# Layer-norm roots computed on VectorE, and expert routing of seven batches inside the last cross-attention batch

## The chip, the cores and the metric

The kernel runs on one core of a Trainium2 chip. The metric is the device time of one execution in microseconds. Each of the core's engines runs a program of its own: PE (TensorE, matrix products and transposes), DVE (VectorE), ACT (ScalarE, functions by table), POOL (GpSimd) and SP (SyncE, which here only issues transfers). They wait for each other by semaphores.

## The reference, cut to what matters

Two decoder layers with a layer norm behind each of six blocks, on x of shape (8, 256, 256): a state-space scan, a recurrent mixer with context, a feed-forward block with quantised weights, causal self-attention, cross-attention to the context, and a mixture of four experts. The change touches the norms from the third block on, and the last two blocks:

```python
def _layernorm(x, axis=-1, eps=1e-05):
    m = jnp.mean(x, axis=axis, keepdims=True)
    v = jnp.var(x, axis=axis, keepdims=True)
    return (x - m) / jnp.sqrt(v + eps)
...
x = _layernorm(x + _L0_ffn_ref(x, ...))
x = _layernorm(x + _L1_attn_ref(x, ...))      # xn = layernorm(x); 16 heads; causal
x = _layernorm(x + _L1_xattn_ref(x, ctx, ...))  # xn = layernorm(x); 16 heads of 64
x = _layernorm(x + _L1_ffn_ref(x, ...))
...
def _L1_ffn_ref(hidden_states, W_router, W1, b1, Wo, bo, ln_gamma, ln_beta):
    logits = x @ W_router                       # 4 experts
    expert_idx = jnp.argmax(logits, axis=-1)
    h = jax.nn.gelu(jnp.einsum('th,ehi->tei', x, W1) + b1, approximate=False)
    intermediate = jnp.einsum('te,tei->ti', onehot, h)
    y = intermediate @ Wo + bo + x
    return _layer_norm(y, ln_gamma, ln_beta)    # eps 1e-12
```

## The kernel before, in words

Tokens are 2048, in 8 batches of 256; a batch is two halves (h) of 128 tokens, one token per partition. The stages follow one another: the scan and the recurrent mixer (0 to about 940 us), the feed-forward block (to about 1070), self-attention (to about 1395), cross-attention (to about 1869), routing, and the experts, called MoE below (from about 1911).

From the feed-forward block on, each stage is written as a body for one batch; `over_batches` runs it for batch 0, for six batches in a loop of three rounds of two, and for batch 7, whose code is written out and may differ (`last`). Banks of the accumulator memory are handed out by a `Plan`: a list of uses in order, each with its bank; a producer waits until the bank's use before has been freed. In both attention stages a batch has eight pairs of heads, p = 0 to 7. For each pair TensorE writes scores (ybank<-x_kT,x_qT), ScalarE takes exponentials (x_e), VectorE normalises them (L1446), TensorE transposes them (cbank<-ident,x_e), ScalarE and VectorE copy them out (x_pt), TensorE multiplies with the values (gbank<-x_pt,x_v). Other work is hung in by place, as "early", "mid" or "late" of pair p: projections for the next batch (tables `X_MID`, `X_LATE`, L497 on), the output product x_out of the batch before (late 1) and its bias, sum and norm (VectorE: `att_bias` late 1, `att_sum` late 2, norm_end late 4). The norm of the next batch's input (a0, x0) starts at early 0 and ends at late 0.

A layer norm has three parts. `norm_start` on VectorE (L1342 to L1351) takes mean and variance and writes variance + eps to lub. `inverse_root` on ScalarE (L775 to L780) does Ln and then Exp with factor -0.5 and gives lrb. `norm_end` on VectorE (L1353 to L1361) waits for it, does one Newton step in three small operations, each waiting for the one before (`link`), and normalises the two halves. Semaphores b_lnu and b_lnr count both ways in the order `norms`. There are 62 such norms: "f", "a0", "a1", "x0", "x1" for each batch, "m0" and "m1" for each of 11 tiles of the MoE. Ln and Exp are in another function table of ScalarE than silu (feed-forward) and gelu (MoE): in the feed-forward block the tables are loaded before (L824) and after (L826) each root, and in the MoE `m_root` (L1018 to L1021) does the same round each root, once between the gelus q = 1 and 2 of the next tile and once between 2 and 3.

Routing follows attention. TensorE transposes all 16 halves (L2164), ScalarE and VectorE copy them (L998, L1587), two groups of four batches get their logits with experts on partitions (L2175), which ScalarE copies (L1002) and TensorE transposes back (L2183). VectorE chooses the expert (L1595 to L1600), TensorE counts ranks (L2189, L2190), VectorE makes destinations (L1606 to L1612), and then `tile_table`, which tells for each tile of 256 places its expert and place. POOL scatters the 16 halves to `moved`, a buffer in device memory sorted by expert (L1724). SP waits for the table, loads the weights of tiles 0 and 1, waits until all 16 scatters have landed, and then issues the rows of tile after tile (L611), each followed by the weights of the tile two further on. Rows go to a ring of four buffers (m_xs), weights to one of four.

In the MoE TensorE transposes the rows of a tile (L2198), does the hidden product (ybank<-m_xT,w) and the output projection (gbank<-w_o,m_hT) behind ScalarE's gelus (L1015); VectorE adds and norms (m0, then m1), and POOL scatters the result to the output.

Of the kernel before, what the change touches and what calls it, by code (L numbers as in the profile page):

```python
# [5 lines left out]
P = 128  # L6
# [3 lines left out]
ALU = mybir.AluOpType  # L10
# [23 lines left out]
MAGIC = 1.5 * 2.0 ** 23  # L34
TINY = 1e-5
# [111 lines left out]
def build_program(nc, dr):  # L147
    ctx = ExitStack()
    with ctx:
# [113 lines left out]
        lrb = sb("lrb", [P, 2])  # L263
# [7 lines left out]
        w_raw = w_1[:, 2:8, :].rearrange("p (a k) n -> p a (k n)", a=3)  # L271

        def work(fn):

            with ExitStack() as region:
# [14 lines left out]
        m_b = work(lambda w: dict(rT=w("m_rT", [P, B, KD, S]), lT=w("m_lT", [P, 2, S]), lg=w("m_lg", [P, 16, NE]),  # L290
                                  oh=w("m_oh", [P, 16, NE]), mx=w("m_mx", [P, 16]), cum=w("m_cum", [P, NE, 17]),
                                  at=w("m_at", [P, 16, NE]), dest=w("m_dest", [P, 16]), desti=w("m_desti", [P, 16], I32),
                                  num=w("m_num", [P, 3, NE]), k256=w("m_k256", [P, B]), gk=w("m_gk", [P, NE, B]),
# [75 lines left out]
        r_lg = sem("r_lg")  # L369
        r_set = sem("r_set")  # L370
        r_lT = sem("r_lT")
# [7 lines left out]
        b_lnu = sem("b_lnu")  # L379
        b_lnr = sem("b_lnr")  # L380
# [98 lines left out]
        def attention_uses(mid, late, sums):  # L479

            body = []
            for p in range(NP):
# [16 lines left out]
        plan_x = Plan(b_full, b_free, plan_a.end, staged(  # L499
# [3 lines left out]
                           {**{p: [(key, 1, 7)] for p, key in X_LATE.items()}, 1: [("out", -1, 7)]},  # L503
                           [(2 * g, g, 6) for g in range(NP // 2)]),
            [("out", B - 1, 7)]))


        steps_of = lambda *body: [(key, b + d) for b in range(B) for key, d in body if 0 <= b + d < B]
        norms = Order(0, steps_of(("f", -1)) + [("f", B - 1), ("a0", 0)] + steps_of(("a0", 1), ("a1", -1))
                      + [("a1", B - 1), ("x0", 0)] + steps_of(("x0", 1), ("x1", -1)) + [("x1", B - 1)]  # L510
                      + [(key, i) for i in range(NT) for key in ("m0", "m1")])
# [113 lines left out]
        def _(act):  # L625
# [185 lines left out]
            def ffn(b, first, last):  # L811
# [11 lines left out]
                if not first:  # L823
                    act.preload_act_table_set("natural_log_exp_and_others")  # L824
                    inverse_root("f", b.near(-1))
                act.preload_act_table_set("silu_and_others")  # L826

            pl, w = plan_f, f_b
            ffn_quantised(Batch(0))
            for h in range(2):  # L830
                ffn_in(Batch(0), h)
            over_batches(act, ffn, own, per=2)
# [3 lines left out]
            inverse_root("f", Batch(B - 1))  # L836
# [70 lines left out]
            def a_body(b, first, last):  # L907
                def beside(when, p):
                    nxt, prev = b.near(1), b.near(-1)
                    if not last:  # L910
                        if (when, p) == ("early", 0):
                            inverse_root("a0", nxt)
# [8 lines left out]
                    if not first:  # L921
                        if (when, p) == ("late", 0):
                            a_sums(prev, 1)
                        if (when, p) == ("late", 3):
                            inverse_root("a1", prev)
# [6 lines left out]
            inverse_root("a0", b0)  # L932
# [5 lines left out]
            over_batches(act, a_body, own, per=20)  # L938
            a_sums(Batch(B - 1), 1)
            inverse_root("a1", Batch(B - 1))  # L940
# [20 lines left out]
            def x_body(b, first, last):  # L961
                def beside(when, p):
                    nxt, prev = b.near(1), b.near(-1)
                    if (when, p) == ("early", 0) and not last:
                        inverse_root("x0", nxt)
# [4 lines left out]
                    if (when, p) == ("late", 3) and not first:  # L970
                        inverse_root("x1", prev)
# [54 lines left out]
            for i in range(NT):  # L1026
# [4 lines left out]
                if i:  # L1031
                    m_root("m0", i - 1)
# [1292 lines left out]
```

## Time and profile before

| | us |
|---|---|
| median of 3 runs (lowest, highest) | 2174.86 (2170.54, 2186.68) |
| the profiled execution | 2175.96 |
| its span (from the first to the last instruction) | 2174.1 |

```profile
PE 1801.1 (83%) x12826; PEld 1094.2 (50%) x12826; DVE 1477.4 (68%) x4272; ACT 1047.1 (48%) x3395; POOL 363.7 (17%) x302
```

The page gives this line first: busy time of each engine, its share of the span, and instructions (PEld is TensorE's loading of weights, beside its products). The busy shares are means over stages with different limits, so the work of reading is done in stretches of the span. All times below are those of the profiled execution, counted from the start of its span. In a row of the timeline stand: start, duration, engine, line of the kernel, operation, out<-in by the names of the program, shape, count, and in brackets the idle time of the engine just before and what ended it.

### The profile page before, as it was taken

Reading aid. Unit: us, or ns where it says so; the run is one execution under the profiler, and the core shown is the slowest. Engines: PE = TensorE matmul, PEld = TensorE weight load, DVE = VectorE, ACT = ScalarE, POOL = GpSimd, SP = SyncE. Lnnn points to the kernel's source line nnn. Section 1 sums busy time; section 2 is a strip of 40 time slices with the busy share of each in tenths; the row PEclk is TensorE's granted clock in tenths of the full one; section 3 lists DMA queues with packets and bytes.
Section 4 is the critical chain, followed back from the end, with each engine's and each line's share of the span. In section 5 each row is a group of like instructions: output and inputs, shape, how many; then the busy total and the mean of one; then the engine's idle time right before and its main releaser. Section 6 shows DMA issues by size and latency. Waiting matters only on the chain.

```text
span 2174.1 us, 43200 instructions
## 1 busy us (share of the span) xinstructions
PE 1801.1 (83%) x12826; PEld 1094.2 (50%) x12826; DVE 1477.4 (68%) x4272; ACT 1047.1 (48%) x3395; POOL 363.7 (17%) x302
## 2 busy tenths in 40 slices
PE   6667999899999967746588889789999999567774
PEld 2113455355445535523355556456666666356663
DVE  5997998799689953478577777636666666414343
ACT  4553565366446621257456556335544445224442
POOL 1660454155225500000000000000000000200101
PEclk9889999899989985568679899899999999779887
DMA  5221121112112210084000000000000000142200
GB/s 187 68 58 40 39 63 34 51 58 63 35 30 58 58 38 31 1 216 85 0 1 2 1 1 0 1 6 6 6 5 5 5 5 0 56 129 76 67 11 7
DMA packets 46517, 87.13 MB, mean 40 GB/s; under 512 B 8206, under 2 KB 24463, under 8 KB 43728
## 3 DMA queue, kind: packets, MB, share of 16 engines
q1 hardware_dynamic: 44592, 81.73, 13.1%
q0 software_dynamic: 1824, 4.21, 0.6%
q8 instruction: 45, 0.74, 0.1%
q14 instruction: 56, 0.46, 0.1%
HBM read 70.15 MB, written 14.46 MB: 39 GB/s over the span
## 4 chain that ended last, share of the span: by engine, by line
PE 62%; DVE 19%; ACT 9%; issue 7%; DMA 1%; POOL 1%; DVEq 1%; SPq 0%; ACTq 0%; POOLq 0%
PE gbank L1741 28%; PE ybank L1826 8%; PE cbank L1801 7%; DVE scan_out L1205 3%; PE cbank L2109 3%; PE ybank L2098 2%; ACT gbank L686 2%; PE cbank L2017 2%; PE cbank L1810 2%; PE ybank L1741 2%; PE ybank L2005 2%; PE gbank L2033 2%; PE cbank L1794 2%; DVE stats L1345 1%; DVE a_e L1446 1%
## 5 line engine op out<-in xcount | busy, mean ns | idle before, releaser
L1712 POOL TENSOR_TENSOR dbx<-um,bc 128x512 f32<-128x512 f32 x256 | 325.1, 1270 | 436.5 <-DVEq L1121 201.8
L1826 PE MATMUL ybank<-scan_out,ident 128*128 128x512 f32 x512 | 304.9, 681 | 41.9 <-DVE scan_out L1213 41.7
L1205 DVE TENSOR_TENSOR_SCAN scan_out<-gbank,dbx 128x260 f32<-128x260 f32 x512 | 326.9, 677 | 3.2 <-POOL dbx L1712 1.4
L686 ACT ACTIVATE gbank<-ee,a_coef 128x256 f32<-128x256 f32 x512 | 244.9, 478 | 69.7 <-DVE scan_out L1205 52.2
L1801 PEld LDWEIGHTS cbank<-gs,a_part 128*128 128x128 bf16 x5120 | 162.7, 98 | 221.0 <-DVE gs L1189 159.9
L1801 PE MATMUL cbank<-gs,a_part 128*128 128x8 f16 x5120 | 200.5, 168 | 29.1 <-DVE gs L1189 26.7
L1724 POOL DMA_INDIRECT moved<-x_row,m_desti x16 | 16.3, 1021 | 1127.4 <-issue 1127.4
L1213 DVE TENSOR_TENSOR scan_out<-scan_out,bc 128x512 f32<-128x512 f32 x256 | 174.7, 682 | 2.3
L701 ACT ACTIVATE s_cur<-cbank 128x16 f32<-128x16 f32 x256 | 47.0, 184 | 212.0 <-PE cbank L1801 212.0
L1741 PE MATMUL gbank<-w_o,m_hT 128*128 128x256 f32 x352 | 101.2, 458 | 55.1 <-ACT m_hT L1015 55.1
L1826 PEld LDWEIGHTS ybank<-scan_out,ident 128*128 128x128 f32 x512 | 79.7, 196 | 111.2 <-DVE scan_out L1213 107.8
L849 ACT ACTIVATE x_e<-ybank,x_nm 128x256 f32<-128x256 f32 x256 | 117.6, 478 | 14.3 <-DVE x_nm L1432 12.2
L1741 PEld LDWEIGHTS gbank<-w_o,m_hT 128*128 128x128 f32 x352 | 82.0, 237 | 74.1 <-ACT m_hT L1015 59.1
L849 ACT ACTIVATE a_e<-ybank,a_nm 128x128 f32<-128x128 f32 (+1 forms) x256 | 103.9, 424 | 7.3 <-DVE a_nm L1432 5.0
L1644 DVE TENSOR_TENSOR resb<-gbank,rows 128x256 f32<-128x256 f32 x22 | 8.3, 420 | 143.1 <-PE gbank L1741 143.1
L1188 DVE TENSOR_TENSOR gsf<-work,s_cur 128x16 f32<-128x16 f32 x256 | 59.4, 232 | 64.7 <-ACT s_cur L701 52.0
L1432 DVE TENSOR_REDUCE x_nm<-ybank 128x2 f32<-128x512 f32 x128 | 82.1, 684 | 23.6 <-PE ybank L2098 23.5
L2017 PE MATMUL cbank<-ident,a_e 128*128 128x128 f32 x384 | 65.7, 315 | 33.4 <-DVE a_e L1446 33.3
L1432 DVE TENSOR_REDUCE a_nm<-ybank 128x1 f32<-128x128 f32 (+1 forms) x256 | 73.4, 349 | 23.5 <-PE ybank L2008 23.5
L1794 PE MATMUL cbank<-pparts,identb 128*128 (+1 forms) x768 | 79.8, 179 | 8.1 <-DVEq L1309 7.3
L1741 PE MATMUL ybank<-m_xT,w 128*128 128x256 f32 x352 | 80.5, 388 | 0.7 <-ACT m_xT L1008 0.7
L1794 PEld LDWEIGHTS cbank<-pparts,identb 128*128 128x128 bf16 x768 | 62.0, 102 | 33.7 <-issue 19.1
(284 smaller groups left out, 3519.8 us busy)
## 6 DMA issues: line engine op xcount, KB each, us to landing
bc<-bcd SPq DMA_DIRECT2D x64, 512.0 KB, 4.8
w<-in_w SPq DMA_DIRECT2D x11, 1024.0 KB, 5.0
moved<-empty SPq DMA_DIRECT2D x1, 8995.0 KB, 45.5
m_xs<-moved SPq DMA_DIRECT2D x11, 257.0 KB, 2.7
xTc<-in_xT SPq DMA_DIRECT2D x4, 512.0 KB, 4.6
ctxT<-in_ctxT SPq DMA_DIRECT2D x1, 2048.0 KB, 13.7
xtk<-in_x_tok SPq DMA_DIRECT2D x4, 512.0 KB, 9.6
x_row<-x2c SPq DMA_DIRECT2D x32, 64.0 KB, 2.1
```

What stands on the lines that cost most here:

```text
L686: act.activation(abar[h][:, :, 1:], btc(ee[:, u % 4, :])[:, 4 * h:4 * h + 4, :], ACT.Identity, scale=a_coef[:, bass.ds(j, 1)], bias=1.0).t ...
L849: ins = act.activation(w["e"][:, n % 4, lo:hi], banks[n % 4][:, lo:hi], ACT.Exp, bias=w["nm"][:, n, h:h + 1], accum_out=w["sm"][:, n, h:h ...
L1205: dve.tensor_tensor_scan(hh[:, u % 2, q].rearrange("p b t -> p (b t)"), abar[h][:, :, :].rearrange("p b t -> p (b t)"), dbx[:, u % 2, q].r ...
L1213: dve.tensor_tensor(btc(hc[:, u % 2, :]), hh[:, u % 2, :, 1:], btc(bc[:, u // 4, 1, :]), ALU.mult).then_inc(hc_ready, 1)
L1432: ins = dve.tensor_reduce(out, scores, AX.X, ALU.max, negate=True)
L1712: pool.tensor_tensor(dbx[:, u % 2, :, 1:], btc(um[:, u % 4, :]), btc(bc[:, u // 4, 0, :]), ALU.mult).then_inc(drive_done, 1)
L1741: ins = pe.matmul(out, lhs, rhs, start=start and q == 0, stop=stop and q == n - 1, skip_group_check=skip)
L1794: pe.matmul(cbank[u % 2][:, 0:16], identb[:, :], pparts[:, bass.ds(j, 1), q, :].rearrange("p o c -> p (o c)"), start=q == 0, stop=False, s ...
L1801: ins = pe.matmul(cbank[u % 2][:, m * B:(m + 1) * B], a_parts[a][:, k, m * P:(m + 1) * P], gs2[:, g, k * B:(k + 1) * B], start=False, stop ...
L1826: pe.matmul(ybank[u % 4][:, :], ident[:, :], hc[:, u % 2, :], start=False, stop=True, skip_group_check=True).then_inc(hc_used, 1)
L2017: ins = pe.transpose(banks[4 + n % 2][:, c], w["e"][:, n % 4, c], ident[:, :])
L2109: ins = pe.transpose(banks[4 + n % 2][:, kt * S + h * P:kt * S + (h + 1) * P], w["e"][:, n % 4, h * S + kt * P:h * S + (kt + 1) * P], iden ...
```

## The change

Roots. `inverse_root` goes from ScalarE with every table load round it, and lub's two semaphores with it. `norm_end` computes the inverse root on VectorE from the bits of lub: a shift right of the integer, a multiply-add with a constant, and three Newton steps of three operations, 11 linked small operations where 3 stood. The count `per` of VectorE's operations in a round of each loop is raised to match.

Routing. Batches 0 to 6 are routed inside the last batch of cross-attention, at the places of a new table; the two groups are batches 0 to 3 and 4 to 6, all on bank 7, which carries no projections there. Batch 7 is routed after attention by a shorter way: its logits are computed with tokens on partitions. POOL scatters after each of now three groups, 8, 6 and 2 halves. VectorE's setup of the routing moves to the start of cross-attention. The buffers of the routing get places of their own.

```diff
+ROOT = float(0x5F3759DF)
...
+        ROUTES = ((0, 8), (8, 14), (14, 16))
+        GROUPS = ((0, 1, 2, 3), (4, 5, 6, 6))
...
+        X_ROUTE = {("mid", 0): ("rt", 0), ("late", 0): ("rt", 1), ("mid", 1): ("rt", 2), ("mid", 2): ("rt", 3), ("late", 2): ("lg", 0),
+                   ("mid", 3): ("bk", 0), ("late", 3): ("rk", 0), ("mid", 4): ("rt", 4), ("late", 4): ("rt", 5), ("late", 5): ("rt", 6),
...
-            def inverse_root(key, b):
-
-                act.wait_ge(b_lnu, norms.place(key, b) + 1)
-                own.did(act.activation(l2b[:, :], lub[:, :], ACT.Ln))
-                own.wait()
-                act.activation(lrb[:, :], l2b[:, :], ACT.Exp, scale=-0.5).then_inc(b_lnr, 1)
...
-            def m_root(key, i):
-                act.preload_act_table_set("natural_log_exp_and_others")
-                inverse_root(key, Batch(i))
-                act.preload_act_table_set("gelu_and_others")
...
-                link(dve.tensor_tensor(l1b[:, :], lrb[:, :], lrb[:, :], ALU.mult))
-                link(dve.scalar_tensor_tensor(l2b[:, :], l1b[:, :], -0.5, lub[:, :], ALU.mult, ALU.mult))
-                link(dve.scalar_tensor_tensor(l1b[:, :], l2b[:, :], 1.5, lrb[:, :], ALU.add, ALU.mult))
...
+                link(dve.tensor_scalar(l2b[:, :].bitcast(I32), lub[:, :].bitcast(I32), 1, None, ALU.logical_shift_right))
+                link(dve.tensor_scalar(l1b[:, :].bitcast(I32), l2b[:, :].bitcast(I32), -1.0, ROOT, ALU.mult, ALU.add))
+                for _ in range(3):
+                    link(dve.tensor_tensor(l2b[:, :], l1b[:, :], l1b[:, :], ALU.mult))
+                    link(dve.scalar_tensor_tensor(l2b[:, :], l2b[:, :], -0.5, lub[:, :], ALU.mult, ALU.mult))
+                    link(dve.scalar_tensor_tensor(l1b[:, :], l2b[:, :], 1.5, l1b[:, :], ALU.add, ALU.mult))
...
+                    if route and last and route[0] == "bk":
+                        route_heads(route[1])
+                    if route and last and route[0] == "rk":
+                        route_ranks(route[1])
...
-            for g in range(2):
-                pool.wait_ge(emptied, 16)
+            pool.wait_ge(emptied, 16)
+            for g, (first, end) in enumerate(ROUTES):
                 pool.wait_ge(r_dest, g + 1)
...
+            pe.wait_ge(x_final, B)
+            for k in range(KD):
+                pe.wait_ge(b_free[k], plan_x.end[k] + 1)
+                for h in range(2):
+                    ins = pe.transpose(banks[k][:, h * P:(h + 1) * P], x_tok[:, 2 * B - 2 + h, k * P:(k + 1) * P], ident[:, :])
+                ins.then_inc(r_xt, 1)
...
+            for h in range(2):
+                ins = product(banks[2][:, h * NE:(h + 1) * NE],
+                              [(r_b["rT"][:, 3, k, h * P:(h + 1) * P], w_r[:, k, :]) for k in range(KD)])
+            ins.then_inc(r_lt, 1)
```

Three places show what this moves. The first is TensorE at the start of the last cross-attention batch, pairs 2 and 3 of scores, before (ybank are scores, cbank transposed exponentials, gbank<-x_pt,x_v the product with values, gbank<-w_o,x_oT the output product of batch 6):

```order
L2098 MATMUL ybank<-x_kT,x_qT 128x256 x4
L2109 MATMUL cbank<-ident,x_e 128x128 x8
L1741 MATMUL gbank<-x_pt,x_v 64x256 x4
L2098 MATMUL ybank<-x_kT,x_qT 128x256 x4
L2109 MATMUL cbank<-ident,x_e 128x128 x8
L1741 MATMUL gbank<-x_pt,x_v 64x256 x4
L1741 MATMUL gbank<-w_o,x_oT 128x256 x16
```

And the same place after:

```order
L2095 MATMUL ybank<-x_kT,x_qT 128x256 x4
L2136 MATMUL gbank<-ident,x_row 128x128 x4
L2106 MATMUL cbank<-ident,x_e 128x128 x8
L1738 MATMUL gbank<-x_pt,x_v 64x256 x4
L2136 MATMUL gbank<-ident,x_row 128x128 x4
L2095 MATMUL ybank<-x_kT,x_qT 128x256 x4
L2136 MATMUL gbank<-ident,x_row 128x128 x4
L2106 MATMUL cbank<-ident,x_e 128x128 x8
L1738 MATMUL gbank<-x_pt,x_v 64x256 x4
L1738 MATMUL gbank<-w_o,x_oT 128x256 x16
```

The transposes of batches 0, 1 and 2 (L2136, gbank<-ident,x_row) have come in ahead of the output product; the logits, the transposing back and the ranks follow later in the batch in the same manner.

The second place is VectorE in the middle of the last cross-attention batch, from the scores' maxima of pair 5 (x_nm) to the normalisation of pair 4 (x_e), as it is after the change:

```order
L1406 TENSOR_REDUCE x_nm<-ybank 128x2 x2
L1529 COPY r_lg<-gbank 128x32
L1533 TENSOR_REDUCE r_mx<-r_lg 128x8
L1534 TENSOR_TENSOR r_oh<-r_lg,r_mx 128x32
L1535 TENSOR_TENSOR r_lg<-r_oh,prio 128x32
L1536 TENSOR_REDUCE r_mx<-r_lg 128x8
L1537 TENSOR_TENSOR r_oh<-r_lg,r_mx 128x32
L1430 COPY x_pt<-cbank 128x512
L1552 SCALAR_TENSOR_TENSOR r_cum<-ones,r_cum,gbank 128x8 x4
L1555 TENSOR_TENSOR r_at<-gbank,r_cum 128x32
L1559 TENSOR_TENSOR r_at<-r_at,r_oh 128x32
L1560 TENSOR_REDUCE r_dest<-r_at 128x8
```

All but the first row and the copy to x_pt are the expert choice and the ranks of batches 0 to 3, which stood behind attention before.

The third place is ScalarE in a tile of the MoE, before (m_hT are gelus, m_xT the transposed rows of the next tile, lub and lrb the root's input and output):

```order
L1015 ACTIVATE m_hT<-ybank,m_b1s 128x256 x4
L1008 ACTIVATE m_xT<-cbank 128x512
L1015 ACTIVATE m_hT<-ybank,m_b1s 128x256 x2
L1019 ACT_TABLE_LOAD
L778 ACTIVATE l2b<-lub 128x2
L780 ACTIVATE lrb<-l2b 128x2
L1021 ACT_TABLE_LOAD
L1015 ACTIVATE m_hT<-ybank,m_b1s 128x256 x2
L1019 ACT_TABLE_LOAD
L778 ACTIVATE l2b<-lub 128x2
L780 ACTIVATE lrb<-l2b 128x2
L1021 ACT_TABLE_LOAD
```

And after:

```order
L1002 ACT_TABLE_LOAD
L992 ACTIVATE m_xT<-cbank 128x512
L999 ACTIVATE m_hT<-ybank,m_b1s 128x256 x2
L992 ACTIVATE m_xT<-cbank 128x512
L999 ACTIVATE m_hT<-ybank,m_b1s 128x256 x8
```

One table load is left ahead of the first tile, and the gelus of a tile stand in one run.

## Rows read from the trace of the kernel before

**Rows 1.** Windows: from:to, length, busy of PE, PEld, DVE, ACT, POOL (instructions), PEclk, DMA share, GB/s.

```profile
950.00:1070.00 120.00, 74.18 (x388) 38.35 (x385) 97.16 (x272) 84.03 (x117) 0.00 (x0) 0.74 0.42 87
1607.00:1662.00 55.00, 54.23 (x307) 37.42 (x307) 33.75 (x91) 27.35 (x90) 0.00 (x0) 1.00 0.02 5
1829.00:1870.00 41.00, 34.86 (x222) 25.45 (x221) 22.05 (x64) 16.57 (x57) 0.00 (x0) 1.00 0.00 1
1870.00:1911.00 41.00, 8.54 (x67) 5.72 (x65) 15.15 (x70) 4.62 (x9) 16.33 (x16) 0.63 0.34 103
1935.00:2155.00 220.00, 164.94 (x665) 138.09 (x663) 85.46 (x300) 97.82 (x168) 19.53 (x20) 0.86 0.14 47
```

**Rows 2.** Timeline of MoE tiles late in the stage, TensorE and ScalarE.

```profile
2102.03 8.95 PE L1741 MATMUL gbank<-w_o,m_hT 128*128 128x256 f32 x32 [5.33 <-ACT m_hT L1015]
2111.26 7.07 PE L1741 MATMUL ybank<-m_xT,w 128*128 128x256 f32 x32
2121.02 0.20 ACT L778 ACTIVATE l2b<-lub 128x2 f32<-128x2 f32 x1 [1.79 <-DVE lub L1351]
2121.48 1.28 ACT L1021 ACT_TABLE_LOAD   x1
2123.67 10.06 PE L1741 MATMUL gbank<-w_o,m_hT 128*128 128x256 f32 x32 [5.34 <-ACT m_hT L1015]
```

**Rows 3.** Timeline of the first MoE tile, TensorE.

```profile
1927.56 7.07 PE L1741 MATMUL gbank<-w_o,m_hT 128*128 128x256 f32 x32
1934.47 0.60 PE L2198 MATMUL cbank<-ident,m_xs 128*128 128x128 f32 x4
```

**Rows 4.** Timeline of an MoE tile late in the stage, VectorE.

```profile
2111.02 0.76 DVE L1644 TENSOR_TENSOR resb<-gbank,rows 128x256 f32<-128x256 f32 x2 [9.73 <-PE gbank L1741]
...
2115.89 0.16 DVE L1357 TENSOR_TENSOR l1b<-lrb 128x2 f32<-128x2 f32 x1 [1.80 <-ACT lrb L780]
...
2121.60 0.16 DVE L1357 TENSOR_TENSOR l1b<-lrb 128x2 f32<-128x2 f32 x1 [0.61 <-ACT lrb L780]
2121.80 0.16 DVE L1358 SCALAR_TENSOR_TENSOR l2b<-l1b,lub 128x2 f32<-128x2 f32 x1
...
2122.19 0.73 DVE L1361 TENSOR_SCALAR m_o<-resb,mvb,l1b 128x256 f32<-128x256 f32 x2
```

**Rows 5.** Groups by line, VectorE, feed-forward stage (965 to 1060).

```profile
L1390 DVE SCALAR_TENSOR_TENSOR f_hv<-ybank,qv,f_sg 128x512 f32<-128x512 f32 x26 | 18.4, 747 | 4.0 <-PE ybank L1741 2.4 <-DVE x_row L1361 1.3
```

**Rows 6.** Groups by line, TensorE, self-attention (1090 to 1390).

```profile
L2017 PE MATMUL cbank<-ident,a_e 128*128 128x128 f32 x378 | 64.7, 316 | 32.8 <-DVE a_e L1446 32.8
```

**Rows 7.** Timeline where cross-attention begins, ScalarE and TensorE.

```profile
1402.93 0.20 ACT L778 ACTIVATE l2b<-lub 128x2 f32<-128x2 f32 x1 [2.86 <-DVE lub L1351]
1403.91 3.78 PE L1741 MATMUL gbank<-cT,w_xkv 128*128 128x256 f32 x8 [4.45 <-ACT x_kT L948]
```

**Rows 8.** Timeline of routing, small operations of VectorE.

```profile
1881.36 0.19 DVE L1596 TENSOR_REDUCE m_mx<-m_lg 128x8 f32<-128x32 f32 x1
1881.58 0.19 DVE L1597 TENSOR_TENSOR m_oh<-m_lg,m_mx 128x32 f32<-128x32 f32 x1
...
1891.38 0.17 DVE L1632 TENSOR_SCALAR m_tab<-m_tl 128x11 int32<-128x11 f32 x1
```

**Rows 9.** Timeline from the end of attention to the first MoE tile.

```profile
1869.02 0.76 DVE L1463 TENSOR_TENSOR resb<-gbank,rows 128x256 f32<-128x256 f32 x2 [9.10 <-PE gbank L1741]
...
1892.42 1.50 POOL L1724 DMA_INDIRECT moved<-x_row,m_desti  x1 [0.30 <-issue]
...
1905.76 0.98 POOL L1724 DMA_INDIRECT moved<-x_row,m_desti  x1 [0.30 <-issue]
1911.02 0.39 SPq L611 DMA_DIRECT2D m_xs<-moved  x1
1913.75 1.12 PE L2198 MATMUL cbank<-ident,m_xs 128*128 128x128 f32 x4 [26.36 <-DMA m_xs<-moved]
```

**Rows 10.** The page's list of transfers: KB each, us from issue to landing.

```profile
w<-in_w SPq DMA_DIRECT2D x11, 1024.0 KB, 5.0
```

More of the change, by code:

```diff
@@ L502, in build_program @@
             attention_uses({p: [(key, 1, 7)] for p, key in X_MID.items()},
-                           {**{p: [(key, 1, 7)] for p, key in X_LATE.items()}, 1: [("out", -1, 7)]},
-                           [(2 * g, g, 6) for g in range(NP // 2)]),
+                           {**{p: [(key, 1, 7)] for p, key in X_LATE.items()}, 1: [("out", -1, 7)]}, x_sums_at),
+            attention_uses(if_last("mid"), {**if_last("late"), 1: [("out", -1, 7)]}, x_sums_at),
             [("out", B - 1, 7)]))
[L508 to L511, printed above, removed]
         W8 = D * F // P // (NS // 2)
@@ L831, in _ @@
                 ffn_in(Batch(0), h)
-            over_batches(act, ffn, own, per=2)
+            over_batches(act, ffn)
             ffn_integers(Batch(B - 1), 1)
@@ L969, in beside @@
                         x_sums(b, p // 2 - 1)
-                    if (when, p) == ("late", 3) and not first:
-                        inverse_root("x1", prev)
+                    route = X_ROUTE.get((when, p))
+                    if route and last and route[0] == "rt":
+                        pl.wait_full(act, route, b)
+                        pl.frees(act.activation(r_b["rT"][:, route[1] % 4].rearrange("p k c -> p (k c)"), banks[7][:, :], ACT.Copy), route)
+                    if route and last and route[0] == "lg":
+                        pl.wait_full(act, route, b)
+                        pl.frees(act.activation(r_b["lT"][:, :], banks[7][:, 0:S], ACT.Copy), route)
                     key = {"mid": X_MID, "late": X_LATE}.get(when, {}).get(p)
@@ new lines, in route_ranks @@
+            def route_ranks(g):
+                t = slice(*ROUTES[g])
+                n = t.stop - t.start
+                oh, at, cum = r_b["oh"][:, t, :], r_b["at"][:, t, :], r_b["cum"]
+                if g < 2:
+                    pl.wait_full(dve, ("rk", g), b7)
+                else:
+                    dve.wait_ge(r_rank, 1)
+                bank = banks[7 if g < 2 else 3]
+                rank, total = (bank[:, 32 * a:32 * a + n * NE].rearrange("p (t e) -> p t e", e=NE) for a in range(2))
+                for e in range(NE):
+                    own.did(dve.tensor_tensor_scan(cum[:, e, t.start + 1:t.stop + 1], ones[:, 0:n], total[:, :, e],
+                                                   cum[:, e, t.start:t.start + 1], ALU.mult, ALU.add))
+                own.wait()
+                own.did(dve.tensor_tensor(at, rank, cum[:, :, t].rearrange("p e t -> p t e"), ALU.add))
+                own.wait()
+                if g < 2:
+                    dve.sem_inc(b_free[7], 1)
+                link(dve.tensor_tensor(at, at, oh, ALU.mult))
+                link(dve.tensor_reduce(r_b["dest"][:, t], at, AX.X, ALU.add))
+                link(dve.tensor_copy(r_b["desti"][:, t], r_b["dest"][:, t]))
+                dve.sem_inc(r_dest, 1)
@@ L1719, in _ @@
             pool.wait_ge(front_done, 1)
[L1720 to L1721 removed]
+            pool.wait_ge(emptied, 16)
+            for g, (first, end) in enumerate(ROUTES):
                 pool.wait_ge(r_dest, g + 1)
[L1723 to L1724 removed]
+                for t in range(first, end):
+                    pool.indirect_dma_start(moved, bass.IndirectOffsetOnAxis(ap=r_b["desti"][:, t:t + 1], axis=0),
                                             x_row[:, t, :], None, bounds_check=ROOM * P - 1, oob_is_err=False).then_inc(r_moved, 16)
```

288 lines of the change are left out of this document (130 added, 158 removed).

## The prediction

> **What bounds the kernel now.** I read the windows by stage first, then the timeline of the mixture-of-experts (MoE) tiles on TensorE, ScalarE and VectorE, then the groups by line for the feed-forward and self-attention stages, then the timeline where the last attention batch passes into routing. No engine bounds the whole; each stage has its own limit [rows 1].
> In the MoE stage TensorE is busy 165 of 220 us. The timeline shows why not more: before each output projection it stands 5.34 us behind the ScalarE gelu [rows 2], and the projection after that pause takes 8.95 to 10.06 us, while the one that followed no pause took 7.07 [rows 2, 3]. The pause comes from the root detour of ScalarE: it waits for VectorE's variance (1.79 us), does Ln and Exp, and loads a table back (1.28 us) before the last gelus. From the first projection to the tenth are 196.1 us (1927.56 to 2123.67), 21.8 per tile [rows 2, 3].
> In the feed-forward stage VectorE does 97 of 120 us [rows 1], and its most frequent large operation waited only 4.0 us in all [rows 5]: VectorE is the bound there. In self-attention TensorE stands 32.8 us behind VectorE's normalised exponentials [rows 6]. In steady cross-attention TensorE is busy 54.2 of 55 us at clock 1.00 and VectorE 33.8 [rows 1]: TensorE bounds. Between the last attention batch and the MoE (1870 to 1911) TensorE does 8.5 of 41 us [rows 1]; the chain there is layer norm, routing, 16 scatters in a row on POOL, then the rows' transfer, on which TensorE waits 26.36 us [rows 9].
>
> **The price of one norm.** A small root operation follows the next by 0.197 us (2121.60 to 2121.80, [rows 4]). The change puts 11 such where 3 stood: 8 x 0.197 = +1.56 us of VectorE per norm. Where VectorE had been waiting for ScalarE's answer, at least 0.58 to 0.61 us of it goes [rows 4], so a norm at the end of a chain costs about +0.97. No row shows the integer shift or the multiply-add on integers; the nearest is a tensor_scalar that writes int32, 0.17 us for 128x11 [rows 8]. I take 0.197 and bound a step by 0.16 (the busy time of a root operation) and 0.22 (from one small routing operation to the next, 1881.36 to 1881.58, [rows 8]): +1.16 to +1.83 per norm.
>
> **Feed-forward.** Seven norms inside the loop and one behind it: 7 x 1.56 + 0.97 = 11.9 on the bounding engine; the idle 4.0 us of VectorE takes up some, and the two ScalarE table loads per batch that go stood beside VectorE's work, so they give little. I take +7, bounds 0 and +12.5 (8 x 1.56).
>
> **Self-attention.** The a0 norm stands just ahead of an exponential normalisation for which TensorE already waits; 7 of these are exposed, +10.9. The a1 norm of the batch before falls beside the v projection and is hidden, save in the last batch (+0.97). A longer pause also makes the work after it slower, as in the MoE; for that +3. I take +15; bounds +5 (half of it taken up) and +25 (16 norms, all exposed).
>
> **Passing into cross-attention.** ScalarE stands 2.86 us blocked in the root for x0 before it may copy out the first keys; TensorE idles 4.45 us for it, and its next projection takes 3.78 us [rows 7]. Without the root on ScalarE the copy comes at once: 4.45 and about half of the 3.78, -6; bounds -3.7 (some of the pause stays for the copy) and -8.2 (all of both).
>
> **Steady cross-attention.** VectorE has over 20 us free per 55; the two norms per batch are +3.1. TensorE sees them only if they fall where VectorE's slack is short: +1, bounds 0 and +10.9 (7 x 1.56).
>
> **Last cross-attention batch.** There TensorE waits for VectorE already: after x_out it stands behind the normalised exponentials at pair after pair, and of the 41 us window it idles 6.1 [rows 1]. The change puts on VectorE the x1 norm (+1.56), two rounds of expert choice (6 operations each, 1.3 at 0.22) and two of ranks (4 scans, 4 operations, about 1.5 and 1.2 with waits): some 7 us. On TensorE seven times 4 transposes and 16 small logit products are added; three of these transposes stand before the x_out product where TensorE, not VectorE, is late: about 2 to 3 us. I take +10; bounds +5 (VectorE's idle time in the second half takes half of it) and +24 (7 and 3 exposed, and 13.7 for POOL's scatters in the way, below).
>
> **From the last batch to the MoE.** Let E be the first step after attention (1869.02). Before, the first tile's rows are issued at E + 42.0 and TensorE begins at E + 44.7 [rows 9]. After, the chain is: norm of batch 7 (about E + 7 with the longer root), 4 transposes, two half copies, 4 products of 4 columns (no copy out and transposing back), choice and ranks for 2 tiles: destinations at about E + 12.4. Only 2 scatters are left instead of 16: the last starts by E + 15, and from the start of the last scatter to the issue of the rows are 5.26 us (1905.76 to 1911.02, [rows 9]), E + 20. But SP's queue also holds two weight loads of 1 MB each that wait for the tile table, which VectorE now finishes only at about E + 17. Before, they were long done when the scatters ended; now the rows stand right behind them on the same queue. One such load took 5.0 us in the median [rows 10], so TensorE starts at about E + 27 and not at E + 23. That is -18; bounds -14 and -22. The eight and six scatters moved into the last batch have time: group 0 is known at half of it, and 14 x 1.28 = 18 us end at about E.
>
> **MoE.** ScalarE's pause is gone: hidden product, transposes and projection follow each other on TensorE, and I take the warm times 7.07 + 7.07 + 0.60, some 0.1 of it overlapping: 14.6 us per tile [rows 2, 3]. VectorE's work per tile is 11.9 us (2111.02 to 2122.92) less its waits of 2.4, plus 2 x 1.56: 12.6 [rows 4], under 14.6, so it isn't the bound. Ten periods: 10 x (21.8 - 14.6) = -72; the last projection, from about 9.5 to 7.07, -2.4; the last two norms stand at the very end, 2 x 0.97 = +1.9. Sum -72.5; bounds -60 (15.9 per tile) and -78 (14.1).
>
> **Sum.** +7 + 15 - 6 + 1 + 10 - 18 - 72.5 = -63.5. The profiled execution took 2175.96 us (span 2174.1), 1.1 over the median of the runs, so the forecast against the median is 2174.9 - 63.5 = 2111.
>
> **Rivals.**
> Scatters against VectorE. Most of the 16 scatters took 0.98 us, but the one that stood beside VectorE's table work took 1.50 [rows 9]. In the last batch 14 scatters run beside VectorE's densest stretch; if each holds VectorE for its 0.98 us, that is +13.7, all on the path: 2125. Against it: in the MoE 20 such instructions, the stores, took 19.53 us in all, 0.98 each [rows 1]. The Trainium skill ("SBUF — State Buffer", Who interferes with whom) says that GpSimd and some VectorE operations, tensor_scalar among them, take a port in turn, and that the loser is blocked for the whole instruction. By that rule the normalisation of the exponentials, a tensor_scalar, would be held up; the 1.50 us agrees with it, and the 0.98 us in the MoE doesn't show it.
> The MoE doesn't come down to TensorE's warm time. A tile's rows wait in a ring of 4 buffers for the store four tiles before, and weights and rows share SP's queue; should a wait of a few us stay in each tile, the projection stays at about 9.5: 14.6 + 2.5 = 17.1 per tile, +25, 2136. For it: every projection behind a pause was slow. Against it: the ring has several us of slack by the store's end (2 x 1.28 on POOL after VectorE).
> Slower: the root's small operations on VectorE cost far more than the old ones, above all those on integers. With c for one such step, a norm adds 11c - 0.6; the stages before the MoE hold about 30 exposed norms, and in the MoE VectorE reaches 14.6 per tile at c = 0.28 and the old period of 21.8 at c = 0.6. At 0.6 these 30 add 30 x (11 x 0.6 - 0.6 - 1.56) = +133 to the +27 above, nothing is won in the MoE and 18 in the passage: 2317. It turns slower at about c = 0.35 (before the MoE 27 + 51, VectorE at 16.0 per tile and so 58 won there, 18 in the passage). Against it: every small row on VectorE that I read lies at 0.15 to 0.2, the one with an int32 result too [rows 4, 8].
> All costs at their upper ends before the MoE (+12.5, +25, +10.9, +24) with the same gains: 2150.
> That the change doesn't do what it says: ScalarE's order after it shows gelus and copies of the MoE without a table load between them, so this is all but excluded.
>
> **How the numbers follow.** Forecast 0.70 (its own range 2090 to 2128), scatters in VectorE's way 0.10, MoE held at 17 per tile 0.12, all costs high 0.05, slower 0.03. The range reaches from 2088 to 2138, which leaves out the top of the MoE rival and what lies above it, and the lowest ends of the gains. A measurement of this kernel tells about 1% (22 us) from no change: faster below 2153 has 0.93, within 1% 0.04, slower 0.03.
>
> **What would show it right or wrong.** MoE: projections 14.5 to 15 us apart, at clock 1.00, no idle behind m_hT; a period over 16 with idle behind m_xs or a store is the second rival. The root rows on VectorE 0.19 to 0.20 apart; 0.4 or more is the third. The first transposes of the MoE 25 to 29 us after the last attention bias. Feed-forward and self-attention longer by 7 and 15. In the last batch, x_e or scatter rows much longer than 0.35 and 0.98 us show the first rival. The forecast is wrong as a whole if the MoE's gain is under 60 us or the stages before it lose over 50.

## The result, and the profile after

The changed kernel takes 2125.26 us (median of 4 runs, 2124.77 to 2127.94), the kernel before in the same comparison 2177.15 us: ratio 0.9761, 95% interval 0.9722 to 0.980. The forecast was 2111 us. The profiled execution took 2127.94 us, its span 2126.1, which is 48.0 us shorter than the span of before. The page's lines of the span and of the engines after (they answer to the one in the section on time and profile):

```profile
span 2126.1 us, 43681 instructions
...
PE 1785.8 (84%) x12838; PEld 1083.5 (51%) x12838; DVE 1556.4 (73%) x4779; ACT 956.1 (45%) x3219; POOL 363.2 (17%) x302
```

The span splits by marks that both traces have, all on VectorE but the first MoE transposes on TensorE: the first f_hv, the end norms of batch 7 behind feed-forward and self-attention, the x0 norms of batches 1 and 7, the last attention bias, the first m_xs transposes. Lengths in us, with the runs told of below (e1 to e8 are the experiments' kernels; before, after, e1 and e8 were run three times or more, the others once, so single runs are read by their stages, and only then by their whole time):

| stage | before | after | e1 | e2 | e3 | e4 | e5 | e6 | e7 | e8 |
|---|---|---|---|---|---|---|---|---|---|---|
| up to feed-forward | 941.7 | 942.4 | 943.9 | 942.5 | 947.7 | 943.1 | 941.1 | 943.6 | 942.2 | 942.7 |
| feed-forward | 124.4 | 131.6 | 124.4 | 124.4 | 131.5 | 131.6 | 131.6 | 131.6 | 131.6 | 124.1 |
| self-attention | 334.7 | 361.6 | 334.9 | 337.9 | 341.2 | 355.4 | 361.5 | 358.1 | 361.5 | 331.0 |
| into cross-attention | 48.4 | 43.2 | 48.4 | 49.8 | 43.3 | 43.1 | 43.2 | 43.2 | 43.2 | 39.9 |
| steady cross-attention | 324.5 | 328.4 | 324.6 | 324.6 | 326.4 | 325.7 | 324.7 | 328.3 | 328.3 | 324.6 |
| last cross-attention batch | 95.3 | 107.0 | 105.6 | 105.2 | 107.2 | 107.2 | 107.5 | 107.1 | 108.8 | 105.0 |
| passage to the MoE | 44.7 | 28.4 | 27.1 | 26.7 | 28.4 | 28.2 | 28.0 | 35.4 | 23.5 | 22.9 |
| MoE | 260.3 | 183.4 | 183.7 | 260.6 | 182.3 | 182.4 | 183.3 | 183.1 | 183.3 | 182.7 |

So the change is -76.9 in the MoE, -16.3 in the passage, -5.2 ahead of cross-attention, and +50.4 in the rest, +26.9 of it in self-attention.

The windows of after, by stage, answer to [rows 1] (columns as there), and the last line is self-attention in the kernel before:

```profile
940.90:1074.00 133.10, 74.33 (x410) 39.45 (x408) 112.04 (x342) 67.27 (x93) 0.00 (x0) 0.81 0.47 110
1074.00:1435.60 361.60, 298.32 (x1904) 192.30 (x1904) 259.66 (x1019) 174.00 (x665) 0.00 (x0) 0.84 0.00 1
1807.30:1914.30 107.00, 96.90 (x589) 66.87 (x588) 63.89 (x195) 48.40 (x153) 13.98 (x14) 0.98 0.05 18
1914.30:1942.70 28.40, 3.93 (x17) 3.47 (x17) 12.10 (x61) 1.67 (x2) 1.96 (x2) 0.58 0.31 116
1942.70:2126.10 183.40, 160.34 (x748) 140.13 (x748) 123.07 (x506) 43.41 (x99) 21.53 (x22) 0.94 0.22 74
...
1066.00:1400.80 334.80, 285.27 (x1896) 186.41 (x1896) 238.85 (x892) 178.93 (x696) 0.00 (x0) 0.86 0.00 1
```

In the MoE TensorE is now busy 160 of 183 us and ScalarE only 43. Its timeline, which answers to [rows 2, 3]:

```profile
2027.30 7.07 PE L1738 MATMUL gbank<-w_o,m_hT 128*128 128x256 f32 x32
2034.20 0.60 PE L2203 MATMUL cbank<-ident,m_xs 128*128 128x128 f32 x4
2034.64 7.07 PE L1738 MATMUL ybank<-m_xT,w 128*128 128x256 f32 x32
2041.55 7.07 PE L1738 MATMUL gbank<-w_o,m_hT 128*128 128x256 f32 x32
```

No bracket stands behind any of them: TensorE waits for nothing, every product is at the warm time, and a tile takes 14.25 us (2027.30 to 2041.55) where it took 21.8. VectorE now waits 1.48 us per tile for TensorE (9.73 in [rows 4]), and its new integer operations cost what the others cost:

```profile
2048.66 0.75 DVE L1646 TENSOR_TENSOR resb<-gbank,rows 128x256 f32<-128x256 f32 x2 [1.48 <-PE gbank L1738]
...
2051.73 0.17 DVE L1328 TENSOR_SCALAR l2b<-lub 128x2 int32<-128x2 int32 x1
2051.94 0.17 DVE L1329 TENSOR_SCALAR l1b<-l2b 128x2 int32<-128x2 int32 x1
2052.14 0.16 DVE L1331 TENSOR_TENSOR l2b<-l1b 128x2 f32<-128x2 f32 x1
2052.34 0.16 DVE L1332 SCALAR_TENSOR_TENSOR l2b<-l2b,lub 128x2 f32<-128x2 f32 x1
```

They start 0.20 to 0.21 us apart. The loss is in self-attention. Two of TensorE's groups by line in that stage after, and the first of them before, over the whole stage ([rows 6] has it over a part):

```profile
L2014 PE MATMUL cbank<-ident,a_e 128*128 128x128 f32 x384 | 71.1, 333 | 46.8 <-DVE a_e L1420 46.5
L1738 PE MATMUL gbank<-w_o,a_oT 128*128 128x256 f32 x64 | 18.8, 443 | 0.6 <-ACT a_oT L899 0.6
...
L2017 PE MATMUL cbank<-ident,a_e 128*128 128x128 f32 x384 | 65.7, 315 | 33.4 <-DVE a_e L1446 33.3
```

And three rows of TensorE's timeline in one batch, behind the a0 norm:

```profile
1232.15 1.29 PE L2014 MATMUL cbank<-ident,a_e 128*128 128x128 f32 x6 [1.86 <-DVE a_e L1420]
1233.37 1.50 PE L2030 MATMUL gbank<-a_pt,a_vm 128*32 128x256 f32 x8
1234.80 2.56 PE L1738 MATMUL gbank<-w_o,a_oT 128*128 128x256 f32 x8
```

TensorE's wait behind the normalised exponentials is 46.5 us, 13 more than before, and the products after a pause of 1.86 us took 1.29, 1.50 and 2.56 us. In the same place of the same batch the timeline of the kernel before has no such pause, and 0.93, 0.84 and 1.99:

```profile
1215.34 0.93 PE L2017 MATMUL cbank<-ident,a_e 128*128 128x128 f32 x6
1216.20 0.84 PE L2033 MATMUL gbank<-a_pt,a_vm 128*32 128x256 f32 x8
1216.98 1.99 PE L1741 MATMUL gbank<-w_o,a_oT 128*128 128x256 f32 x8
```

The granted clock of the whole stage is 0.84, against 0.86 before; TensorE's busy time for the same work rose from 285.3 to 298.3 us. So in this execution half of the loss is waiting and half is slower work behind the waits. The halves are not firm. Three experiments below, e5, e6 and e7, leave this stage as it is in the changed kernel, and two of them lie furthest apart, e5 (first line) and e6:

```profile
1072.60:1434.10 361.50, 301.72 (x1903) 193.99 (x1904) 259.69 (x1019) 174.33 (x665) 0.00 (x0) 0.82 0.00 1
1075.20:1433.30 358.10, 291.18 (x1904) 188.15 (x1904) 259.22 (x1019) 174.31 (x665) 0.00 (x0) 0.86 0.00 1
```

For the same products TensorE is busy 10.5 us longer in one than in the other, and the stage is 3.4 us longer. Over the four executions with the new roots (after, e5, e6, e7) the stage takes 360.7 us and TensorE is busy 297.0 in the mean; over the three with the old roots (before, e1, e2) it is 335.8 and 287.5. By these means the loss is 24.9 us, 9.5 of it slower work. A difference of 3.5 us in this stage is no more than its executions show without any edit.

### The profile page after: what moved, and what is told of

Read it like the earlier page. It is cut to its first block, busy times and chain, and to the rows that moved or that the text cites. A ratio compares the mean times of both kernels' runs of the same rounds, so it can differ in the third digit from the quotient of the medians.

```text
span 2126.1 us, 43681 instructions
## 1 busy us (share of the span) xinstructions
PE 1785.8 (84%) x12838; PEld 1083.5 (51%) x12838; DVE 1556.4 (73%) x4779; ACT 956.1 (45%) x3219; POOL 363.2 (17%) x302
## 4 chain that ended last, share of the span: by engine, by line
PE 62%; DVE 21%; issue 8%; ACT 6%; DMA 1%; DVEq 1%; SPq 1%; ACTq 0%; POOL 0%; POOLq 0%
PE gbank L1738 26%; PE ybank L1823 9%; PE cbank L1798 8%; PE ybank L1738 4%; DVE scan_out L1177 3%; PE cbank L2106 3%; ACT gbank L692 2%; PE cbank L2014 2%; PE ybank L2095 2%; PE cbank L1807 2%; PE cbank L1791 2%; PE gbank L2030 1%; DVE a_e L1420 1%; PE ybank L2002 1%; DVE hs L1368 1%
## 5 line engine op out<-in xcount | busy, mean ns | idle before, releaser
L1798 PE MATMUL cbank<-gs,a_part 128*128 128x8 f16 x5120 | 200.5, 168 | 29.2 <-DVE gs L1161 26.9
L1721 POOL DMA_INDIRECT moved<-x_row,r_desti x16 | 15.9, 996 | 1151.6 <-issue 1125.0
L2014 PE MATMUL cbank<-ident,a_e 128*128 128x128 f32 x384 | 71.1, 333 | 46.8 <-DVE a_e L1420 46.5
L2014 PEld LDWEIGHTS cbank<-ident,a_e 128*128 128x128 f32 x384 | 53.2, 168 | 61.6 <-issue 44.7
L1791 PEld LDWEIGHTS cbank<-pparts,identb 128*128 128x128 bf16 x768 | 62.0, 102 | 35.4 <-issue 19.1
L2106 PE MATMUL cbank<-ident,x_e 128*128 128x128 f32 x512 | 68.9, 278 | 11.9 <-DVE x_e L1420 11.9
L1738 PE MATMUL gbank<-w_o,m_hT 128*128 128x256 f32 x352 | 77.9, 380 | 0.9 <-ACT m_hT L999 0.9
```

Of the source, the lines that this page charges most:

```text
L1738: ins = pe.matmul(out, lhs, rhs, start=start and q == 0, stop=stop and q == n - 1, skip_group_check=skip)
L1791: pe.matmul(cbank[u % 2][:, 0:16], identb[:, :], pparts[:, bass.ds(j, 1), q, :].rearrange("p o c -> p (o c)"), start=q == 0, stop=False, s ...
L1798: ins = pe.matmul(cbank[u % 2][:, m * B:(m + 1) * B], a_parts[a][:, k, m * P:(m + 1) * P], gs2[:, g, k * B:(k + 1) * B], start=False, stop ...
L2014: ins = pe.transpose(banks[4 + n % 2][:, c], w["e"][:, n % 4, c], ident[:, :])
L2106: ins = pe.transpose(banks[4 + n % 2][:, kt * S + h * P:kt * S + (h + 1) * P], w["e"][:, n % 4, h * S + kt * P:h * S + (kt + 1) * P], iden ...
```

## The experiments

All edits are against the changed kernel.

**e1: the roots of the stages before the MoE back on ScalarE.** The old root code returns for six kinds of norm (x0b is the x0 norm of batch 0), the MoE roots and the routing stay.

```diff
+        ON_ACT = ("f", "a0", "a1", "x0b", "x0", "x1")
...
+                if key in ON_ACT:
+                    dve.wait_ge(b_lnu, norms.place(key, b) + 1)
+                    dve.wait_ge(b_lnr, norms.place(key, b) + 1)
+                    link(dve.tensor_tensor(l1b[:, :], lrb[:, :], lrb[:, :], ALU.mult))
...
```

> The changed kernel with the roots of the feed-forward, self-attention and cross-attention norms back on ScalarE (with their table loads in the feed-forward stage); only the MoE roots stay on VectorE, the routing stays changed. Theory (the longer VectorE roots cost what the stages before the MoE have lost): feed-forward -7, self-attention -27, steady cross-attention -4, the root ahead of cross-attention +6 (ScalarE blocked again), last batch about -2, so about 2092 us, and the MoE unchanged at 14.25 us per tile. Rival (the stages before the MoE lost time for another reason, for example instruction loading or the clock alone): self-attention keeps over 15 of its 27, and the time stays above 2105 us.

Measured: 2094.37 us, ratio to before 0.9586 (0.9544 to 0.9627), clear of the changed kernel's interval. Every stage from feed-forward to steady cross-attention is back at its old length within 0.2 us (the part ahead of them, which the edit doesn't touch, took 2.2 more), and the MoE stays at 183.7. The VectorE roots are what those stages lost; the rival falls.

**e2: the routing alone.** The MoE roots and their table loads are back on ScalarE too.

```diff
+        ON_ACT = ("f", "a0", "a1", "x0b", "x0", "x1", "m0", "m1")
...
+                if i:
+                    m_root("m0", i - 1)
...
```

> All 62 roots on ScalarE as before, MoE table loads too; only the routing is changed. Theory (routing gives back in the last batch much of what it wins behind it): last batch +10, passage -16 to -18, the rest as before, so about 2177 - 7 = 2170 us. Rival (the last batch lost time through the longer roots, not through the routing): last batch at most +3, so about 2162 us. The MoE period must be 21.8 us again.

Measured: 2173.55 us. Last batch 105.2, +9.9; passage 26.7, -18.0; MoE 260.6. The routing costs in the last batch more than half of what it gives behind it, a net -8. Of the last batch's +11.7 in the changed kernel, only 1.8 is the longer root. Self-attention took 337.9 here with the root code of before, 3.2 more than there, which is most of what the whole time is above the theory's 2170. The rival falls.

**e3 and e4: one of the two self-attention norms back on ScalarE.** The edit of e1 with

```diff
+        ON_ACT = ("a0",)
```

in e3, and with ("a1",) in e4.

> The changed kernel with only the a0 roots (input norm of self-attention, ends ahead of an exponential normalisation for which TensorE waits) back on ScalarE. Theory (a0 is exposed in each batch and the longer pause puts TensorE's next products at the lower clock, so a 1.56 us root costs about 3): self-attention -22 to -27, 2099 to 2103 us. Rival (both norms of a batch are exposed at 1.56 each and the clock has no part): -12, 2113 us.

> The changed kernel with only the a1 roots (output norm of self-attention, beside the v projection) back on ScalarE. Theory (a1 is hidden but for the last batch): 0 to -4, so 2121 to 2125 us. Rival (both norms of a batch are exposed at 1.56 each): -12, 2113 us.

Measured: e3 2109.87 us, self-attention 341.2, so a0 holds 20.4 of the 26.9 us: a little less than the theory's 22, and far from the rival's 12. Its whole time stayed above the forecast mainly because the part ahead of feed-forward, which the edit doesn't touch, took 5.3 us more in that execution. e4 2118.68 us, self-attention 355.4, so a1 holds 6.2, more than the theory's 4 and half of the rival's 12. Taken the other way round, against e1 where both are on ScalarE, a0 costs 20.5 (e4) and a1 6.3 (e3), so the two shares hold and add up. How much of a0's is slower products is not settled: TensorE's busy time rises by 13.1 us from e3 to the changed kernel, and by 8.1 from e1 to e4 (287.5 to 295.5). Steady cross-attention became 2 to 2.7 us shorter in both, though nothing in it was edited; e5 is about that.

**e5: no return to a loop's start.** In the changed kernel steady batches take 55.5, 57.6, 55.2, 57.7 and 55.2 us, and at the return of the loop two engines pause for nothing that the profile shows, as the timeline of the changed kernel has it:

```profile
1629.84 0.68 DVE L1430 COPY x_pt<-cbank 128x512 f32<-128x512 f32 x1
...
1632.02 0.47 ACT L843 ACTIVATE x_e<-ybank,x_nm 128x256 f32<-128x256 f32 x1 [2.40 <-issue]
...
1632.62 0.75 DVE L1317 BATCH_NORM_STATS2 stats<-x_row 128x6 f32 x2 [2.09 <-issue]
```

```diff
-            over_batches(dve, x_body, own, per=96)
+            for n in range(B):
+                x_body(Batch(n), n == 0, n == B - 1)
```

and the same on ScalarE.

> The changed kernel with the cross-attention loop of ScalarE and of VectorE written out batch by batch, so that these two engines never go back to a loop's start there; every operation and its order stay. Theory (the two batches of 57.6 us among those of 55.2 to 55.5 owe 2.2 us each to a pause of these engines at the loop's return): no pause of 2 us ahead of the norm's first operation or of the exponentials, all batches 55.2 to 55.5, about 2121 us. Rival (the longer roots themselves make every second batch longer): batches of 57.6 stay, 2125 us.

Measured: 2122.99 us; all five batches 55.5, the stage 324.7. The same place in its trace:

```profile
1628.30 0.68 DVE L1431 COPY x_pt<-cbank 128x512 f32<-128x512 f32 x1
1628.90 0.74 DVE L1318 BATCH_NORM_STATS2 stats<-x_row 128x6 f32<-128x256 f32 x2
```

The pause is the return's, not the root's; the rival falls. Which engine's pause TensorE felt, e9 below shows: there ScalarE still pauses at both returns of this loop, VectorE doesn't, and the batches take 55.5 us (56.3 in e3, where ScalarE's pauses are 3.98 and 4.05):

```profile
1613.18 0.74 DVE L1317 BATCH_NORM_STATS2 stats<-x_row 128x6 f32 x2
...
1614.50 0.47 ACT L843 ACTIVATE x_e<-ybank,x_nm 128x256 f32<-128x256 f32 x1 [2.14 <-issue]
```

So the 2.1 us of a batch are VectorE's.

**e6: the scatters held back.**

```diff
             pool.wait_ge(emptied, 16)
+            pool.wait_ge(x_final, B)
```

> The changed kernel with POOL's scatters of all three groups held back until batch 7 has its norm. Theory (the scatters beside VectorE cost it under 1 us in all: rows of x_e and x_row a tenth or a quarter longer): last batch 106 instead of 107, and the passage to the MoE 7 to 10 us longer since 16 scatters stand in a row again, so about 2133 us. Rival (scatters and VectorE lock each other out, 14 x 0.98): last batch 93 to 96.

Measured: 2132.22 us. Last batch 107.1, the same as with 14 scatters in it; passage 35.4, +7.0. The 16 scatters then start from 1919.17 to 1938.64, about 1.3 us apart:

```profile
1919.17 1.16 POOL L1722 DMA_INDIRECT moved<-x_row,r_desti  x1 [1154.45 <-issue]
...
1938.64 0.98 POOL L1722 DMA_INDIRECT moved<-x_row,r_desti  x1 [0.30 <-issue]
```

Scatters beside VectorE cost this stage nothing that can be seen, and moving them there is worth 7 us at the passage. The rival falls.

**e7: table and rows early.**

```diff
                 link(dve.tensor_scalar(w["tab"][:, 1, :], ...))
...
+                dve.sem_inc(r_table, 1)
                 for m in range(NF):
...
-            for i in range(2):
-                tile_weights(i)
+            tile_weights(0)
             sp.wait_ge(r_moved, 16 * 16)
             for i in range(NT):
                 tile_rows(i)
+                if i == 0:
+                    tile_weights(1)
```

(ScalarE waits for 2 on r_table instead of 1.) In the changed kernel the passage reads, which answers to [rows 9]:

```profile
1914.28 0.75 DVE L1437 TENSOR_TENSOR resb<-gbank,rows 128x256 f32<-128x256 f32 x2 [9.03 <-PE gbank L1738]
...
1930.12 0.98 POOL L1721 DMA_INDIRECT moved<-x_row,r_desti  x1 [0.30 <-issue]
1933.66 1.52 SPq L611 DMA_DIRECT2D w<-in_w  x2
1935.96 0.39 SPq L617 DMA_DIRECT2D m_xs<-moved  x1
...
1942.69 1.09 PE L2203 MATMUL cbank<-ident,m_xs 128*128 128x128 f32 x4 [16.14 <-DMA m_xs<-moved]
```

From the issue of the rows to the first transposes are 6.7 us; before it was 2.7 (1911.02 to 1913.75, [rows 9]).

> The changed kernel with SP released by the tile table itself, ahead of the gathering of the expert biases that only ScalarE needs, and with the weights of tile 1 issued behind the rows of tile 0 instead of ahead of them. Theory (the rows of tile 0 stand behind 2 MB of weights): first MoE transposes 24 to 25.5 us after the last attention bias instead of 28.4, about 2122 us. Rival (the rows wait for the last scatter's landing alone): 27 to 28.4 still, 2125 us.

Measured: 2124.22 us; passage 23.5, -4.9. The rows now take 4.3 us:

```profile
1915.61 0.75 DVE L1438 TENSOR_TENSOR resb<-gbank,rows 128x256 f32<-128x256 f32 x2 [10.72 <-PE gbank L1740]
...
1933.17 0.37 SPq L611 DMA_DIRECT2D w<-in_w  x1
1934.74 0.39 SPq L617 DMA_DIRECT2D m_xs<-moved  x1
1935.94 1.47 SPq L611 DMA_DIRECT2D w<-in_w  x2
1939.06 1.08 PE L2205 MATMUL cbank<-ident,m_xs 128*128 128x128 f32 x4 [11.18 <-DMA m_xs<-moved]
```

The edit has two parts, and the rows tell them apart. Counted from the last attention bias, SP's first load of weights is issued at 17.6 us instead of 19.4, which is the table's part, and the rows of tile 0 follow it after 1.6 instead of 2.3, which is the order's; with the shorter landing, 2.4, that makes the 4.9. The last scatter starts at 15.8 us in both, so it isn't what held the rows of the changed kernel. The passage gained more than the theory allowed, and the whole time less (a longer last batch in that execution, 108.8). The rival falls.

**e8: the parts together.** The edit of e1 with

```diff
+        ON_ACT = ("f", "a0", "a1", "x0", "x1")
```

so that the root just ahead of cross-attention and the MoE roots are on VectorE; the edits of e7; the attention loops of VectorE and the cross-attention loop of ScalarE written out as in e5.

> What the runs so far point to, together: MoE roots and the root just ahead of cross-attention on VectorE, all other roots on ScalarE; changed routing; the table and the rows early; the attention loops of VectorE and the cross-attention loop of ScalarE written out. Theory (the parts add up): the 2094 us of the run with the stage roots on ScalarE, -5 ahead of cross-attention, -3 at the passage, 0 to -3 for the loop returns in self-attention, so 2083 to 2087 us. Rival (the parts hide each other): 2090 us or more.

Measured: 2075.58 us, ratio to before 0.9536 (0.9512 to 0.956). It beats both kernels, and the forecast: self-attention took 331.0, 3.9 less than in e1, and VectorE's two pauses at the loop's return, 2.51 and 2.32 us in e1, are gone from its trace; the way into cross-attention came to 39.9, shorter than in any other kernel, for which no run shows the reason. The rival falls.

**e9 and e10: how the price of a0 grows.** The a0 roots get one and six Newton steps instead of three (with one, that norm is less exact), 5 and 20 operations instead of 11.

```diff
-                for _ in range(3):
+                for _ in range({"a0": 1}.get(key, 3)):
```

(in e10 with 6).

> The changed kernel with one Newton step instead of three in the a0 roots alone (5 linked operations instead of 11; the a0 norm is less exact). Self-attention takes 341.2 us with 3 operations there (a0 on ScalarE) and 361.6 with 11. Theory (about half of what a0 costs is TensorE at its lower level after a pause grown past some length, not the operations' time): with only 2 more operations than before the clock part does not set in, self-attention 341 to 345 us. Rival (each operation costs the same share, 2.5 us per operation over the eight batches): 346 us or more.

> The same with six Newton steps in the a0 roots alone (20 linked operations). Theory (the lower level has been paid for, only time of operations is added): 9 x 0.197 x 7 to 8 batches = 12 to 14 us more than with 11 operations, self-attention 374 to 376 us. Rival (each operation costs the same share, 2.5 us per operation): 384 us.

Measured: e9 2106.69 us, e10 2148.54. The window of the stage in e3, with 3 operations on VectorE (columns as in [rows 1]):

```profile
1079.20:1420.40 341.20, 285.13 (x1903) 185.93 (x1904) 248.31 (x954) 176.94 (x681) 0.00 (x0) 0.88 0.00 1
```

In e9, with 5:

```profile
1073.80:1418.70 344.90, 289.45 (x1904) 188.17 (x1904) 251.31 (x971) 173.97 (x665) 0.00 (x0) 0.86 0.00 1
```

In e10, with 20:

```profile
1073.30:1455.30 382.00, 306.88 (x1903) 199.36 (x1904) 271.23 (x1090) 174.25 (x665) 0.00 (x0) 0.80 0.00 1
```

With 3, 5, 11 and 20 operations the stage takes 341.2, 344.9, 361.6 and 382.0 us; TensorE's busy time for the same products is 285, 289, 298 and 307 us, at clock 0.88, 0.86, 0.84 and 0.80. From 3 to 20 operations that is 40.8 us, or 2.4 us per operation over the eight batches, where its own time is 8 x 0.197 = 1.6; 21.8 of the 40.8 are TensorE's longer products. Step by step an operation costs 1.9, 2.8 and 2.3 us, and with a stage that moves by 3.5 us unedited this can't be told from one price for all. e9 lies in the theory's range, but only 1.1 us under the rival's, so it decides nothing. e10, at 382.0, is 6 us above the theory's range and 2 under the rival. So the theory falls: the slower work is not paid once, it grows with the pause. The rival, the same price for each operation, is near all four kernels, at 2.4 and not 2.5.

## Why the prediction was right, and where it was off

The direction, the stages that win and the stages that pay came out as forecast, and the time lies in the range and in the likeliest case's own range; the forecast itself was 14 us too low, 12 of them from one term. Luck has a part in how near it came: the MoE won 4.4 us more than forecast, which covers what steady cross-attention and the last batch cost beyond it (2.9 and 1.7). The stages before the MoE's passage lost 44.5 us net where the sum had 27, not far from the 50 that the prediction named as its sign of being wrong as a whole. And 2125 is the very time of its first rival, but not for that rival's reason (below).

- **MoE, -72.5 forecast, -76.9 measured.** ScalarE's root detour was the pause (e2, with the roots back, takes 260.6), and TensorE bounds the stage without it; a tile takes 14.25 us, not 14.6. The second rival, a wait that stays in each tile, shows nowhere: no row of the steady tiles has a bracket.
- **Passage, -18 forecast, -16.3 measured.** The rows do stand behind the weights (e7). They were issued 21.7 us after the last attention bias, not 20, and TensorE began 6.7 us after that, where the forecast had 7. The longer root of batch 7, 1.3 to 1.7 us of the passage (28.4 against 27.1 and 26.7 in e1 and e2), was in the forecast.
- **Into cross-attention, -6 forecast, -5.2 measured**, and +5.2 again in e1, which puts the root back.
- **Feed-forward, +7 forecast, +7.2 measured**, gone in e1.
- **Last batch, +10 forecast, +11.7 measured**, nearly all the routing's (e2).
- **Self-attention, +15 forecast, +26.9 measured: the step that failed.** The place was right, a0 ahead of a normalisation for which TensorE waits (e3: 20.4 of 26.9). Its size was not: the operations of a0's eight norms are 8 x 1.56 = 12.5 us, and some 8 more came on top. The term "A longer pause also makes the work after it slower, as in the MoE; for that +3" measured 13.0 us of longer products (TensorE busy 285.3 to 298.3), or 9.5 in the mean of the executions above. "The a1 norm of the batch before falls beside the v projection and is hidden, save in the last batch (+0.97)" measured 6.2 (e4); why it isn't hidden stays open. The upper bound of 25 was passed too, in three of the four executions with these roots: it priced each norm at its operations' time, and had nothing for slower products.
- **Steady cross-attention, +1 forecast, +3.9 measured.** TensorE did hide the roots, as the sum said: 324.7 in e5 with all roots on VectorE. What was added is VectorE's pause at the loop's return, which no step held.

The first rival, scatters in VectorE's way, is refuted by e6. Single rows beside scatters are longer (the pair of normalisations to x_row took 0.99 us at 1889.12, and 0.74 at 1850.41 before), but the stage's length doesn't change. The rule of the Trainium skill ("SBUF — State Buffer", Who interferes with whom), that the one that loses the shared port waits for the other's whole instruction, here 0.98 us, does not show in these 0.25 us; the page states it for a VectorE mode, and no run shows whether these rows were in it. The third rival fell with the integer rows at 0.17 us.

## What to carry to other kernels

A few small linked operations cost the kernel nothing where no engine waits for them (steady cross-attention in e5, 324.7 us against 324.5); ahead of an operation for which TensorE waits they cost more, in slower products behind the pause, here 20.4 us for a0 where 8 operations in 8 batches at 0.197 us are 12.6. Read the price of such a wait from rows of the same products behind a longer pause and behind none, as the 2.56 and 1.99 us above, and from more than one execution. The same edit can be right in one stage and wrong in another: here the root belongs on VectorE where TensorE waits for ScalarE (the MoE, the first norm ahead of cross-attention), and on ScalarE where VectorE is the bound or TensorE waits for VectorE (feed-forward, in spite of its table loads, and self-attention: e1 against the changed kernel, ratios to before 0.9586 and 0.9761). Work moved into a full stage was not free: seven batches of routing cost 10 us there to save 18.

## What the runs showed that was not expected

Going back to a loop's start can cost an engine time: in these runs 2.1 to 2.8 us on VectorE, and 2.1 to 4.1 on ScalarE (4.05 in e3). In the kernel before, VectorE shows such a pause twice in self-attention and never in cross-attention; in the changed kernel it shows in both, and on ScalarE in cross-attention too, whose loop had become shorter. In e3, e4 and e9 VectorE's cross-attention loop has the same operations in the same order as in the changed kernel, and no pause; only the code ahead of it is shorter. So length alone does not decide it, and where the loop lies in the program has a part. The page counts 78 instruction transfers on one queue in the changed kernel, 56 before, 67 in e3, e4 and e9, and 63 in e5:

```profile
q14 instruction: 78, 0.64, 0.1%
```

The Trainium skill ("Runtime: NRT & Kernel Launch", Instruction fetch mechanics) says that a branch taken to code outside the small window of instructions held has to fetch it first, and gives this as one reason to write loops out; e5, the transfers and the dependence on place agree. Which loops will pause was not settled.
